# One round of sums for layer norm and rms norm; first value product moved one batch ahead and its bank swapped

## The edit

In the norm that also makes the rms norm, the variance of the normalised values is computed from the variance that is already there (variance times the square of the first factor), so the second round of squares and sums is left out; the rms output is made from the deviation with the product of both factors, and the diagonals of the two factors are made one after the other in two buffers. In the cross attention the first of the three value products of a batch moves from slot 1 of that batch to slot 7 of the batch ahead of it, and from bank m1_ps to m0_ps; the queries of the next batch are placed in m0_ps too, their copy by ScalarE follows the exponentials and the copy of the sums in slot 5, and the waits on the banks change with that.

```diff
--- before.py
+++ after.py
@@ -108,6 +108,8 @@
 def norm_phase(nc, res, src_gate, want_rms, ph, nxt):
 
 
+
+
     XT, XN, UPD = res["XT"], res["XN"], res["UPD"]
     tokens = res["tokens"]
     W, N = chunks_of(tokens)
@@ -120,7 +122,9 @@
         sq = sb("sq", [C, N, W])
         ones = sb("ones", [ROWS, C])
         sd = sb("sd", [ROWS, NT])
-        diag = sb("diag", [ROWS, N, PER, ROWS])
+        both = sb("both", [ROWS, NT])
+        square = sb("square", [ROWS, NT])
+        diag = sb("diag", [ROWS, 1 if want_rms is None else 2, N, PER, ROWS])
         mean_ps = ctx.enter_context(nc.psum_tensor(ph + "mean", [C, N, 512], F32))
         var_ps = ctx.enter_context(nc.psum_tensor(ph + "var", [C, 512], F32))
         ones_ready = sem("ones_ready")
@@ -131,6 +135,10 @@
         var_done = sem("var_done")
         sd_ready = sem("sd_ready")
         rstd_ready = sem("rstd_ready")
+        left = sem("left")
+        left_ready = sem("left_ready")
+        both_sd_ready = sem("both_sd_ready")
+        both_ready = sem("both_ready")
         diag_ready = sem("diag_ready")
         wide_done = sem("wide_done")
         xn_ready = sem("xn_ready")
@@ -150,28 +158,25 @@
 
         @block.tensor
         def _(pe):
-            def squares_mean(rnd):
-
-                for n in range(N):
-                    pe.wait_ge(sq_ready, rnd * N + n + 1)
-                    for t in range(PER):
-                        mm = pe.matmul(var_ps[0:ROWS, n * PER + t:n * PER + t + 1], sq[:, n, t * ROWS:(t + 1) * ROWS], res["avg"][:, 0:1], start=True, stop=True)
-                mm.then_inc(var_done, 1)
-
             def widen(rnd):
                 for n in range(N):
                     pe.wait_ge(diag_ready, rnd * N + n + 1)
-                    pe.matmul(mean_ps[:, n, 0:W], ones[:, :], diag[:, n, :, :].rearrange("r t q -> r (t q)"), start=True, stop=True).then_inc(wide_done, 1)
+                    if rnd:
+                        pe.wait_ge(xn_ready, n + 1)
+                    pe.matmul(mean_ps[:, n, 0:W], ones[:, :], diag[:, rnd, n, :, :].rearrange("r t q -> r (t q)"), start=True, stop=True).then_inc(wide_done, 1)
 
             for n in range(N):
                 if src_gate is not None:
                     pe.wait_ge(x_ready, n + 1)
                 pe.matmul(mean_ps[:, n, 0:W], res["avg"][:, :], XT[:, cols(n)], start=True, stop=True).then_inc(mean_done, 1)
-            squares_mean(0)
+            for n in range(N):
+                pe.wait_ge(sq_ready, n + 1)
+                for t in range(PER):
+                    mm = pe.matmul(var_ps[0:ROWS, n * PER + t:n * PER + t + 1], sq[:, n, t * ROWS:(t + 1) * ROWS], res["avg"][:, 0:1], start=True, stop=True)
+            mm.then_inc(var_done, 1)
             pe.wait_ge(ones_ready, 1)
             widen(0)
             if want_rms is not None:
-                squares_mean(1)
                 widen(1)
 
         @block.scalar
@@ -182,21 +187,15 @@
             act.wait_ge(var_done, 1)
             act.activation(sd[:, :], var_ps[0:ROWS, 0:NT], ACT.Sqrt, bias=res["eps"][0:ROWS, 0:1]).then_inc(sd_ready, 1)
             if want_rms is not None:
-                for n in range(N):
-                    act.wait_ge(xn_ready, n + 1)
-                    act.activation(sq[:, n, :], XN[:, cols(n)], ACT.Square).then_inc(sq_ready, 1)
-                act.wait_ge(var_done, 2)
-                act.activation(sd[:, :], var_ps[0:ROWS, 0:NT], ACT.Sqrt, bias=res["eps"][0:ROWS, 0:1]).then_inc(sd_ready, 1)
+                act.wait_ge(left_ready, 1)
+                act.activation(both[:, :], both[:, :], ACT.Sqrt, bias=res["eps"][0:ROWS, 0:1]).then_inc(both_sd_ready, 1)
 
         @block.vector
         def _(dve):
-            def reciprocals(rnd):
-                dve.wait_ge(sd_ready, rnd + 1)
-                dve.reciprocal(sd[:, :], sd[:, :]).then_inc(rstd_ready, 1)
-                dve.wait_ge(rstd_ready, rnd + 1)
+            def make_diag(rnd, factor):
                 for n in range(N):
-                    dve.tensor_tensor(diag[:, n, :, :], res["ident"][0:ROWS, 0:ROWS].unsqueeze(1).to_broadcast([ROWS, PER, ROWS]),
-                                      sd[:, n * PER:(n + 1) * PER].unsqueeze(2).to_broadcast([ROWS, PER, ROWS]), ALU.mult).then_inc(diag_ready, 1)
+                    dve.tensor_tensor(diag[:, rnd, n, :, :], res["ident"][0:ROWS, 0:ROWS].unsqueeze(1).to_broadcast([ROWS, PER, ROWS]),
+                                      factor[:, n * PER:(n + 1) * PER].unsqueeze(2).to_broadcast([ROWS, PER, ROWS]), ALU.mult).then_inc(diag_ready, 1)
 
             if src_gate is not None:
                 for n in range(N):
@@ -206,16 +205,29 @@
                     dve.wait_ge(x_ready, n + 1)
                 dve.wait_ge(mean_done, n + 1)
                 dve.tensor_tensor(dev[:, n, :], XT[:, cols(n)], mean_ps[:, n, 0:W], ALU.subtract).then_inc(dev_ready, 1)
-            reciprocals(0)
+            dve.wait_ge(sd_ready, 1)
+            dve.reciprocal(sd[:, :], sd[:, :]).then_inc(rstd_ready, 1)
+            dve.wait_ge(rstd_ready, 1)
+            if want_rms is not None:
+                dve.tensor_tensor(square[:, :], sd[:, :], sd[:, :], ALU.mult).then_inc(left, 1)
+                dve.wait_ge(left, 1)
+                dve.tensor_tensor(both[:, :], var_ps[0:ROWS, 0:NT], square[:, :], ALU.mult).then_inc(left_ready, 1)
+            make_diag(0, sd)
+            if want_rms is not None:
+                dve.wait_ge(both_sd_ready, 1)
+                dve.reciprocal(both[:, :], both[:, :]).then_inc(left, 1)
+                dve.wait_ge(left, 2)
+                dve.tensor_tensor(both[:, :], both[:, :], sd[:, :], ALU.mult).then_inc(both_ready, 1)
+                dve.wait_ge(both_ready, 1)
+                make_diag(1, both)
             for n in range(N):
                 dve.wait_ge(wide_done, n + 1)
                 dve.tensor_tensor(XN[:, cols(n)], dev[:, n, :], mean_ps[:, n, 0:W], ALU.mult).then_inc(xn_ready, 1)
             if want_rms is not None:
                 w, out = want_rms
-                reciprocals(1)
                 for n in range(N):
                     dve.wait_ge(wide_done, N + n + 1)
-                    dve.scalar_tensor_tensor(out[:, cols(n)], XN[:, cols(n)], w, mean_ps[:, n, 0:W], ALU.mult, ALU.mult).then_inc(h_ready, 1)
+                    dve.scalar_tensor_tensor(out[:, cols(n)], dev[:, n, :], w, mean_ps[:, n, 0:W], ALU.mult, ALU.mult).then_inc(h_ready, 1)
 
 
 def load_phase(nc, res, ins, ph, nxt):
@@ -551,11 +563,11 @@
             def keys(s, u):
                 pe.matmul(m0_ps[:, 0:SW], wk[:, :], ctxT[:, s, u * SW:(u + 1) * SW], start=True, stop=True).then_inc(k_done, 1)
 
-            def values(s, u):
+            def values(s, u, bank):
                 for jj in range(VJ):
                     j = u * VJ + jj
                     m = keys_of(j)
-                    mm = pe.matmul(m1_ps[0:m, jj * C:(jj + 1) * C], ctxT[:, s, j * KC:j * KC + m], wv[:, :], start=True, stop=True)
+                    mm = pe.matmul(bank[0:m, jj * C:(jj + 1) * C], ctxT[:, s, j * KC:j * KC + m], wv[:, :], start=True, stop=True)
                 mm.then_inc(v_done, 1)
 
             def sum_penalties(b):
@@ -565,7 +577,7 @@
                     mm = pe.matmul(m0_ps[:, 0:T], ones[:, 0:C], pen0[:, j, :], start=(j == 0), stop=(j == KCH - 1))
                 mm.then_inc(live_done, 1)
 
-            def place_queries(b):
+            def place_queries(b, bank):
 
                 if masked:
                     pe.wait_ge(qlive_ready, b + 1)
@@ -573,7 +585,7 @@
                     pe.wait_ge(qstack_dma, 16 * 3 * GROUPS)
                 for p in range(PAIRS):
                     x = qlive[:, p // 2, :] if masked else qstack[:, p // 2, b * T:(b + 1) * T]
-                    mm = pe.matmul(m1_ps[:, p * T:(p + 1) * T], res["qsel"][:, p % 2, :], x, start=True, stop=True)
+                    mm = pe.matmul(bank[:, p * T:(p + 1) * T], res["qsel"][:, p % 2, :], x, start=True, stop=True)
                 mm.then_inc(qpack_done, 1)
 
             def turn_maxima(b, g):
@@ -660,8 +672,7 @@
                     if t == 0 and not last:
                         if not first:
                             pe.wait_ge(ctx_dma[1 - s], 16 * (i + s))
-                        if b:
-                            pe.wait_ge(mT_ready, 4 * b - 2)
+                        pe.wait_ge(v_ready, SB * b + 1)
                         keys(1 - s, 0)
                     if t == 1 and not last:
                         pe.wait_ge(krest_ready, SB * (b + 1) + 1)
@@ -670,14 +681,18 @@
                         pe.wait_ge(krest_ready, SB * (b + 1) + 2)
                         keys(1 - s, 2)
                     if t == 3:
-                        pe.wait_ge(v_ready, SB * b + 1)
-                        values(s, 1)
+                        if not first:
+                            pe.wait_ge(mT_ready, 4 * b)
+                        values(s, 1, m1_ps)
                     if t == 4:
```

(54 more changed lines are left out.)

## What the kernel has to compute

```python
def _layernorm(x, axis=-1, eps=1e-05):
    m = jnp.mean(x, axis=axis, keepdims=True)
    v = jnp.var(x, axis=axis, keepdims=True)
    return (x - m) / jnp.sqrt(v + eps)

def _rmsnorm(x, w):
    rms = jnp.sqrt(jnp.mean(x * x, axis=-1, keepdims=True) + EPS)
    return w * (x / rms)

# cross attention
q = query @ qw.T + qb
k = key @ kw.T + kb
v = value @ vw.T + vb
scores = jnp.einsum('bhqd,bhkd->bhqk', qh * scale, kh)
scores = jnp.where(mask[:, None] == 0, jnp.float32(-1000000000.0), scores)
probs = jax.nn.softmax(scores, axis=-1)
out = jnp.einsum('bhqk,bhkd->bhqd', probs, vh)
return out @ ow.T + ob
```

## The kernel as it stood

| what | value |
|---|---|
| time, median of 3 runs | 2217.85 us (2216.8 to 2221.78) |
| profiled execution, its own time | 2215.81 us |
| its span | 2213.9 us |
| TensorE matmul (PE) busy | 2073.4 us, 94% |
| VectorE (DVE) busy | 1538.2 us, 69% |
| ScalarE (ACT) busy | 1344.9 us, 61% |
| GpSimd (POOL) busy | 846.5 us, 38% |
| mean granted clock of TensorE | 0.966 |

### One profiled run, no edit

The page is one execution under the profiler, slowest core; times in us unless marked ns, Lnnn a source line. Parts: engine busy times, 40 slices in busy tenths (PEclk is TensorE's granted clock), DMA queues, the critical chain, the costliest instruction groups (busy, mean ns, idle before and its releaser), DMA issues. The chain is left out here.

```text
span 2213.9 us, 76368 instructions
## 1 busy us (share of the span) xinstructions
PE 2073.4 (94%) x30296; PEld 1488.4 (67%) x30298; DVE 1538.2 (69%) x4505; ACT 1344.9 (61%) x2358; POOL 846.5 (38%) x734
## 2 busy tenths in 40 slices
PE   4999999999999999979989779999999999999789
PEld 2677777777777777758875357777767667777545
DVE  3777777777777777746754567777777777777455
ACT  2566666666666666632233257777767767777466
POOL 4555555555555555305542222222322223222021
PEclk7999999999999999989988899999999999999889
DMA  6655555555556555310001264455445544554200
GB/s 178 153 150 147 145 148 144 145 146 146 147 146 145 145 146 147 99 35 2 0 1 51 53 151 116 113 140 140 114 113 137 133 125 113 124 145 112 78 6 14
DMA packets 88356, 248.73 MB, mean 112 GB/s; under 512 B 17656, under 2 KB 20128, under 8 KB 87840
## 3 DMA queue, kind: packets, MB, share of 16 engines
q1 hardware_dynamic: 77696, 194.99, 36.3%
q10 hardware_dynamic: 10400, 49.72, 7.4%
HBM read 90.45 MB, written 0.92 MB: 41 GB/s over the span
## 5 line engine op out<-in xcount | busy, mean ns | idle before, releaser
L900 DVE CUSTOM_DVE_ANT_0 p_scratch<-p_row_ps,p_maskb 128x500 f32<-128x500 f32 x768 | 503.1, 674 | 215.1 <-issue 208.3
L902 DVE TENSOR_REDUCE p_mxp<-p_row_ps 128x1 f32<-128x500 f32 x768 | 496.2, 674 | 167.5 <-PE p_row_ps L599 164.8
L622 PEld LDWEIGHTS p_sT_ps<-p_qpack,p_kpack 128*128 128x128 bf16 (+1 forms) x6144 | 440.9, 100 | 219.5 <-issue 63.3
L622 PE MATMUL p_sT_ps<-p_qpack,p_kpack 128*128 128x112 bf16 (+1 forms) x6144 | 548.3, 213 | 6.3 <-ACT p_qpack L810 1.6
L599 PE MATMUL p_row_ps<-p_kpack,p_qpack 128*128 128x500 bf16 x1536 | 526.1, 380 | 24.7 <-DVE p_mxp L902 14.0
L778 ACT ACTIVATE p_pT<-p_sT_ps 128x896 f32<-128x896 f32 x512 | 468.9, 916 | 59.7 <-PE p_sT_ps L622 51.9
L505 POOL TENSOR_TENSOR p_kpart<-p_krest,p_zero 128x500 bf16<-128x500 f32 x192 | 195.6, 1019 | 613.5 <-DVE p_krest L925 613.2
L638 PE MATMUL p_pv_ps<-p_pT,p_vx 128*32 128x112 f32 (+1 forms) x12288 | 406.0, 263 | 7.2 <-issue 6.3
L638 PEld LDWEIGHTS p_pv_ps<-p_pT,p_vx 128*32 128x32 f32 (+1 forms) x12288 | 286.2, 110 | 44.4 <-issue 8.3
L618 PE MATMUL p_sT_ps<-p_pen,identb 128*128 128x448 bf16 (+2 forms) x1024 | 284.3, 306 | 2.5 <-ACT p_qpack L810 1.2
L780 ACT ACTIVATE p_pT<-p_sT_ps 128x448 f32<-128x448 f32 x512 | 278.2, 543 | 0.0
(11 more groups left out here) (255 smaller groups left out, 2366.7 us busy)
## 6 DMA issues: line engine op xcount, KB each, us to landing
p_kpack<-p_kpart SPq DMA_DIRECT2D x768, 187.5 KB, 6.1
x_ctxT<-in_ctxT ACTq DMA_DIRECT2D x60, 750.0 KB, 7.6
p_maskb<-in_mask SPq DMA_DIRECT2D x64, 328.1 KB
p_maskT<-in_maskT SPq DMA_DIRECT2D x32, 336.0 KB, 6.5
p_kpack<-p_ones SPq DMA_DIRECT2D x8, 375.0 KB, 5.2
e_w<-in_w SPq DMA_DIRECT2D x1, 2064.0 KB
e_w<-in_w SPq DMA_DIRECT2D x1, 2048.0 KB
p_qstack<-p_kpack ACTq DMA_DIRECT2D x16, 112.0 KB, 5.0
```

Source lines behind the costliest of these rows:

```text
L622: mm = pe.matmul(sT_ps[0:m, k, c:c + ROWS].rearrange("x (h q) -> x h q", q=T), kpack[:, s, t, j * KC:j * KC + m], qpack[:, s, t, :, 0:T], ...
L900: dve.tensor_tensor_reduce(scratch[:, turn, :], bank, maskb[:, s, k * SW:(k + 1) * SW].bitcast(F32), 1.0, -3.0e38, ALU.add, ALU.max, mxp[: ...
L902: dve.tensor_reduce(mxp[:, t, k:k + 1], bank, AX.X, ALU.max).then_inc(s_taken, 1)
```

## A guess before measuring

TensorE's streaming was taken to bound the first attention, alternating waits the second, a serial ping-pong of engines the norm. Terms: -5.5 + 6 - 5 + 2.5 = -2, so about 2215 us; range 2203 to 2228.

## On the chip

The kernel needs nearly the same time, 0.28% less.

| | before | after |
|---|---|---|
| median time | 2217.32 us (2210.16 to 2224.19, 20 runs) | 2212.94 us (2206.31 to 2219.41, 20 runs) |
| ratio after to before | | 0.9972, 95% interval 0.9961 to 0.9984 |
| span of the profiled execution | 2213.9 us | 2212.3 us |
| first attention, first row product to that of the last slot | 889.98 us | 899.40 us |
| norm with rms norm, XT update to next phase | 28.90 us | 21.28 us |

A forecast was written before the change was run, and what follows sets the result against it.

The forecast's parts named there:

- a norm that saves 5.5 us: Norm between layers: 3.0 us of idle VectorE disappears, and some 2.5 us go because the XN multiplies overlap the widening.
- a first attention that loses 6: First attention: +0.2 us a batch times 31, about 6 us slower; TensorE streams there, so exposed waits count in full.
- a second that gains 5: Second attention: about -0.15 us a batch times 31, 5 us less; several waits alternate there.
- starts of the attentions that lose 2.5: Start of each attention: gains an exposed product and copy, together about 2.5 us more.
- The forecast's first term: Norm: the path from the last XN multiply's end to the second reciprocal, about 3.0 us of idle VectorE, disappears.
- The forecast's second term: Norm: some 2.5 us less because the four 0.62 us XN multiplies now overlap the widening.
- The mechanism of that loss: Both attentions: queries in the other bank must wait for the copies of the maxima, exposing 0.28 us; +0.3 us a batch.
- The wait of the third key product in slot 2: Attentions: slot 1 becomes 0.9 us shorter, so the third key product waits 0.1 to 0.3 us for its remainder.
- a 0.33 us wait for the exponentials in slot 6: Second attention: the exponentials no longer stand behind the 1.10 us query copies, which returns a 0.33 us wait.
- The 0.39 us: Second attention, slot 7: the moved value product fills TensorE's wait for the maxima, 0.39 us.

## Looking back

### Why the prediction was right where it was, and which steps missed

The forecast was 2215 us, a net gain of about 2 us, from a norm that saves 5.5 us, a first attention that loses 6, a second that gains 5, and starts of the attentions that lose 2.5. Measured were 2212.94 us against 2217.32, ratio 0.9972 (0.9961 to 0.9984). The direction and the range held. That the sum came so close is in part luck: the norm gave more than was forecast, and the attentions reached their sum by other terms.

**The main cause of the gain is the norm.** With the norm changed alone the kernel took 0.9981 of the time before (0.9964 to 0.9997). The stretch from the update of XT to the next phase fell from 28.90 to 21.28 us in the whole change; it took 19.7 to 21.6 us in all four profiles with the new norm and 28.5 to 29.7 us in all three with the old one. The forecast's first term is borne out: the second round of squares, sums and root, with 3.03 us of idle VectorE, leaves the serial chain. Between the end of the first widening and the start of the second, TensorE's rows had 4.66 us before and have none after.

The forecast's second term, 2.5 us because the four XN multiplies would now overlap the widening, names the wrong cause. Before the change three of these multiplies already started while the first widening ran, from 978.64 to 984.27 us:

```profile
980.51 0.62 DVE L212 TENSOR_TENSOR XN<-p_dev,p_mean 128x448 f32<-128x448 f32 x1 [0.41 <-PE p_mean L164]
982.00 0.62 DVE L212 TENSOR_TENSOR XN<-p_dev,p_mean 128x448 f32<-128x448 f32 x1 [0.87 <-PE p_mean L164]
983.50 0.62 DVE L212 TENSOR_TENSOR XN<-p_dev,p_mean 128x448 f32<-128x448 f32 x1 [0.87 <-PE p_mean L164]
```

What came in its place is TensorE's pace. The two widenings took 5.63 and 5.62 us before and 8.32 us together after, 2.93 us less. Before, TensorE paused for 1.31 us ahead of the second one, whose window had a granted clock of 0.68; after, the second follows the first without a pause, and from 992 us on the granted clock is 0.99. The second widening took 3.2 us in all four profiles with the new norm, against 5.3 to 6.0 us with the old one. The Trainium skill, "TensorE: Matmul & The Clock Gate", section "Part 1: The HAM clock gate", says that half rate is the default and that activity releases it; the trace agrees, with 0.50 in the window to 992 us and 0.99 in the next. The 4.66 and 2.93 us, 0.3 us less for the two added small products and 0.3 us more from an earlier start of the next phase, make up the 7.6 us.

**The attentions are close to neutral, because one half of their change pays for the other.** With the attention part alone the ratio was 0.9991 (0.9976 to 1.0007). A batch has eight slots, 0 to 7, one for each pair of heads. The move of the value product is a gain: it leaves 0.89 us in slot 1 and costs 0.69 us (first attention) and 0.33 us (second) in slot 7, where it fills waits for VectorE. It also costs 0.07 and 0.25 us in slot 2, where the third key product now waits for VectorE to empty its bank. That leaves 0.14 and 0.32 us a batch in the run with the queries in their old bank, some 14 us over 31 batches. The queries' move to the bank of the maxima (m0_ps, which ScalarE is still emptying of the maxima as slot 5 begins) is a loss: done alone, together with the later place of their copy, it made the kernel 0.65% slower (0.4 to 0.9%), by 0.21 us in slot 5 of each batch, some 13 us over 31 batches of both attentions. With the whole change but the queries in their old bank, the kernel took 0.9898 of the time before, and with their copy in its old place too 0.9882 (0.986 to 0.9904), against 0.9972 for the whole change. By these ratios the move of the queries gives back more than two thirds of what the change could have gained.

The mechanism of that loss was forecast: in the old bank the eight query products ran in the shadow of ScalarE's copies of the maxima, which the next score products wait for anyway; in the new bank they must wait for those copies themselves, and their own time comes into the open. It was put at 0.3 us a batch, from the 0.28 us that they take, and measured 0.21 and 0.20 us.

**Steps that missed.**
- The first attention was to lose 0.2 us a batch by its waits; its slots lost 0.07 (28.04 to 28.11). The wait of the third key product in slot 2 came to 0.07 us there, not 0.1 to 0.3; in the second attention it came to 0.25 us, as forecast.
- In the second attention a 0.33 us wait for the exponentials in slot 6 was to vanish, and the slot to become shorter. The wait did vanish, but the slot stayed at 3.19 us. The wait had stood on the weight loads of the score products, beside row products that still ran: without it the first of their matmuls started only 0.01 us earlier in the slot (median of 30 batches). The row product behind them waits for VectorE's maxima before the change (0.30 us) and after it (0.33 us), and starts 0.94 us into the slot both times. The forecast counted a weight-load wait in full that was hidden. Slot 7 made up for it: it took in 0.89 us of work for 0.33 us, so 0.56 us were filled, not 0.39. The 0.39 us is the idle time on the matmul's row, whose neighbours' ends are modelled; on the weight load of the same row product before the change it was 0.55 us:

```profile
1619.48 0.10 PEld L599 LDWEIGHTS p_row_ps<-p_kpack,p_qpack 128*128 128x128 bf16 x1 [0.55 <-DVE p_mxp L902]
```

- The two starts were to cost 2.5 us. No cost shows. At the second start the added product lies in TensorE's wait for the transfer of the queries, which fell from 10.31 to 7.09 us; the forecast had not asked what TensorE waits for there. The first row product of the first attention starts at 54.05 us against 54.42, but this start lies at 53.5 to 56.4 us in the four profiles with the added product and at 53.1 to 54.8 us in the three without, so 1 us more or less would not show.
- Pauses were no term of the forecast. In the profiled first attention TensorE's starts exceed the slot medians by 3.0 us in sum before and by 11.2 us after (the first batch, which fills the pipeline, left out). They make up most of the 9.4 us by which the first attention is longer in these two traces; its medians add up to 2.2 us. That it came out near the forecast 6 us is luck.

One such pause, in slot 7 of a batch of the first attention, after:

```profile
840.62 0.83 PE L570 MATMUL p_m_ps<-x_wv,x_ctxT 128*128 128x128 f32 x6
...
842.99 0.30 PEld L570 LDWEIGHTS p_m_ps<-x_wv,x_ctxT 128*128 128x128 f32 x2 [1.74 <-issue]
```

TensorE stops in the middle of a group of eight matmuls with nothing to wait for. In the trace a 16,384 byte packet of the instruction queue starts at 840.12 us and takes 1.45 us; the matmuls resume 1.4 us after its end. The pause in the second attention before the change that ends at 1623.0 us has such a packet at 1620.32 us, of 1.23 us. Of the 14 pauses of this kind over 0.6 us in the attentions of the two traces, 13 end 1.2 to 1.6 us after the end of such a packet, and one 0.7 us after. The Trainium skill, "Runtime: NRT & Kernel Launch", section "Instruction fetch mechanics", says that an engine refills its instructions in blocks of 16 KiB over a DMA queue of its own and that crossing a block is mostly hidden. The trace agrees on the size (231 packets, 3.78 MB); that single pauses follow such packets at so even a distance speaks for refills that were not hidden, though no run changed the instruction stream alone.

**What stays open.** In the first attention the pauses were 7.1 to 11.2 us in the three profiles with the queries in the bank of the maxima and 3.0 to 5.0 us in the four with the queries in the old one, and that attention took 897.9 to 899.6 us against 885.1 to 890.2. In the second attention there is no such order: the pauses were 8.0 to 18.9 us against 11.2 to 15.2, and its length differs by 7 us between profiles with the same attention code (781.6 and 789.0 us with the old one). That is one profile each, and why the swap should bring pauses in the first attention was not tested. Also, with the queries in their old bank and their copy in its old place, the slot medians and the norm account for about 22 of the 26 us of the ratio (7.6 + 31 x 0.14 + 31 x 0.32 us); the rest was not traced to a cause.

### What to carry to other kernels

When work is moved to another buffer to fill a gap, ask of that buffer what you ask of the gap: who holds it last, and whether the work so far ran in the shadow of just that holder. Here moving a product into an idle wait gained 0.14 and 0.32 us a batch, and a bank with a later release took 0.2 us of it back, 62 times over; the product could have moved without the queries changing their bank. When a wait is to go away, ask what ran beside it and what waits behind it: a 0.33 us wait on weight loads vanished here and its slot kept its length, as row products ran beside it and the next one waited for another engine. And where a serial chain of short stages is cut, look at the clock of TensorE at its end: here the second widening, once it followed the first without a pause, took 3.2 us where it had taken 5.6.

### What the runs showed of the hardware

- A loss can hide in a busy engine. The matmul rows fill 27.99 of 28.11 us of a batch of the first attention after the change:

```profile
438.16:466.27 28.11, 27.99 (x449) 20.15 (x445) 20.56 (x88) 18.58 (x34) 15.89 (x12) 1.00 0.61 148
```

  Still the wait for the copies of the maxima is worth 0.21 us there; it shows on the weight loads alone (17.0 us over 28 batches).
- With the queries in their old bank and the old order the runs spread over 3.4 us (2195.24 to 2198.64, 5 runs); of the whole change they spread over 13 us (20 runs). The cause was not looked for.
